# Bias filling shared between ScalarE and TensorE, small steps by pairs of groups, projection of a group in one stretch, and a new prologue in a relational graph layer with normalisation

## The diff under test

The biases of graphs 0 and 1 of a group are filled by ScalarE, those of graphs 2 and 3 by a TensorE matmul of 512 columns; group 0 is filled by VectorE and group 1 wholly by ScalarE. On TensorE the projection of a group is one stretch, followed by transposes and the aggregation of the previous group. In groups 0 to 11 the variance, the power and the shift are done for two groups at a time, and ScalarE normalises one graph of each group; the last four groups share the normalisation among the engines in another way. The prologue warms TensorE with passes over a matrix of ones, loads the bias on the other queue, takes the load of group 0 to ScalarE's queue, and holds the loads of x and adj until the weight is in.

```diff
...
-WARM_UP = 16
-FILLED = 2
+PAIRED = 12
 STEEP = 1024.0
 
-NORM_POOL = {LAST - 1: (), LAST: ()}
-NORM_ACT = {LAST - 1: (0, 1, 2, 3), LAST: ()}
-NORM_DVE = {LAST: (0, 1, 2, 3)}
+NORM_POOL = {LAST - 3: (0, 1, 2, 3), LAST - 2: (), LAST - 1: (), LAST: ()}
+NORM_ACT = {LAST - 3: (), LAST - 2: (0, 1, 2, 3), LAST - 1: (0, 1), LAST: (0, 1)}
+NORM_DVE = {LAST - 1: (2, 3), LAST: (2, 3)}
...
             return sum_ps[g % 2][:, span(graphs), :]
 
         def norm_pool(g):
-            return NORM_POOL.get(g, (0, 1, 2, 3))
+            return NORM_POOL.get(g, (0, 1, 2))
 
         def norm_act(g):
-            return NORM_ACT.get(g, ())
+            return NORM_ACT.get(g, (3,))
 
         def norm_dve(g):
             return NORM_DVE.get(g, ())
+        def unit(g, i=0):
+            return g // 2 + 1 if g < PAIRED else PAIRED // 2 + g - PAIRED + i + 1
+        def of_unit(tile, g, i=0):
+            if g < PAIRED:
+                return tile[:, g // 2 * 2:g // 2 * 2 + 2, :]
+            return tile[:, g:g + 1, span(parts(g)[i])]
...
             sp.dma_start(w_nat[:, 0, :], w_loop).then_inc(w_in, 16)
+            sp.dma_start(bias_f[:, 0, :], b_loop.partition_broadcast(128)).then_inc(bias_in, 16)
+            sp.dma_start(bias_f[:, 1, :], bg_loop.partition_broadcast(128)).then_inc(bias_in, 16)
...
-            load_x(0)
+            sp.wait_ge(w_in, 16)
             for g in range(1, AHEAD):
...
-            sp.wait_ge(o_dve, through(norm_dve, LAST) + 1)
+            sp.wait_ge(o_dve, through(norm_dve, LAST))
             store(LAST, parts(LAST)[1])
...
+            pool.memset(ones[:, :].bitcast(F32), 1.0).then_inc(ones_ready, 1)
             pool.memset(ident[:, :], 0.0).then_inc(ident_cleared, 1)
-            pool.memset(shares[:, :].bitcast(F32), 1.0 / HALF).then_inc(const_ready, 1)
-            pool.memset(minus_half[:, :], -0.5).then_inc(const_ready, 1)
+            pool.memset(minus_half[:, :, :], -0.5).then_inc(half_ready, 1)
             pool.wait_ge(ident_cleared, 1)
...
+            pool.wait_ge(half_ready, 1)
+            pool.memset(shares[:, :].bitcast(F32), 1.0 / HALF).then_inc(shares_ready, 1)
             pool.wait_ge(bias_in, 32)
...
+            def make_rstd(g, i=0):
+                pool.wait_ge(var_ready, unit(g, i))
+                half = minus_half[:, 0:2, :] if g < PAIRED else minus_half[:, 0:1, span(parts(g)[i])]
+                pool.tensor_tensor(of_unit(rstd, g, i), of_unit(var_eps, g, i), half, ALU.pow)\
+                    .then_inc(rstd_ready, 1)
...
             def normalise(g):
-                if norm_pool(g):
...
-            for g in range(GROUPS):
-                if g >= 1:
-                    normalise(g - 1)
+                pool.wait_ge(shift_ready, unit(g))
+                for b in norm_pool(g):
+                    ts = pool.tensor_scalar(rows[:, g, b, :], rows[:, g, b, :], rstd[:, g, b:b + 1],
+                                            shift[:, g, b:b + 1], ALU.mult, ALU.add)
+                ts.then_inc(o_pool, 1)
+            for g in range(0, PAIRED, 2):
                 make_rstd(g)
+                normalise(g)
+                normalise(g + 1)
+            make_rstd(LAST - 3)
+            normalise(LAST - 3)
+            make_rstd(LAST - 2)
+            make_rstd(LAST - 1)
+            make_rstd(LAST, 0)
+            make_rstd(LAST, 1)
...
+            def ones_into(bank):
+                return pe.matmul(bank, ones[:, :], ones[:, :].unsqueeze(1).broadcast_to([128, 4, 128]),
+                                 start=True, stop=True)
+            def touch_banks():
+                for i in range(4):
+                    mm = ones_into(hg_ps[i // 2][:, i % 2 * 2:i % 2 * 2 + 2, :, :].rearrange("p b a d -> p (b a) d"))
+                mm.then_inc(banks_touched, 1)
+            def keep_busy(i, n):
                 for _ in range(n):
-                    pe.transpose(hg_ps[0][:, 0, 0, :], ident[:, :], ident[:, :])
+                    ones_into(xT_ps[i][:, :].rearrange("p (b d) -> p b d", b=4))
 
             def transpose_x(g):
...
+            def add_bias(g):
+                if g == 2:
+                    pe.wait_ge(shares_ready, 1)
+                    pe.wait_ge(bias_step, 2)
+                pe.wait_ge(vals_ready, upto(g - 2))
+                pe.matmul(hg_ps[g % 2][:, 2:4, :, :].rearrange("p b a d -> p b (a d)"), shares[:, :],
+                          bias_rows[:, :, :].broadcast_to([128, 2, 2 * D]), start=True, stop=True,
+                          skip_group_check=True)
+            def project_hi(g, i):
+                for b in parts(g)[i]:
+                    for w in (wcat_hi, wcat_lo):
                         pe.matmul(hg_ps[g % 2][:, b, :, :], xT_hi[:, g % 2, b * N:(b + 1) * N], w[:, :, :],
-                                  start=clear and b % 2 == 0 and i == 0, stop=True, skip_group_check=True)
-            def project_lo(g, graphs):
-                for b in graphs:
+                                  start=False, stop=True, skip_group_check=True)
+            def project_lo(g, i):
+                for b in parts(g)[i]:
                     mm = pe.matmul(hg_ps[g % 2][:, b, :, :], xT_lo[:, g % 2, b * N:(b + 1) * N], wcat_hi[:, :, :],
                                    start=False, stop=True, skip_group_check=True)
-                return mm
...
+            pe.wait_ge(ones_ready, 1)
+            touch_banks()
+            keep_busy(0, 1)
             pe.wait_ge(ident_ready, 1)
-            keep_busy(WARM_UP)
             pe.wait_ge(wg_in, 16)
             pe.transpose(sum_ps[1][:, 0, :], wg_nat[:, 0, :], ident[:, :]).then_inc(wgT_done, 1)
             pe.wait_ge(w_in, 16)
             pe.transpose(sum_ps[0][:, 0, :], w_nat[:, 0, :], ident[:, :]).then_inc(wT_done, 1)
+            keep_busy(0, 1)
             pe.wait_ge(wgT_copied, 1)
-            pe.matmul(hg_ps[1][:, 0, 0, :], w_nat[:, 0, :], wgT[:, 0, :], start=True, stop=True)\
+            pe.matmul(xT_ps[1][:, 0:128], w_nat[:, 0, :], wgT[:, 0, :], start=True, stop=True)\
                 .then_inc(wprod_done, 1)
+            keep_busy(0, 1)
             transpose_x(0)
 
             pe.wait_ge(wlo_ready, 2)
-            pe.wait_ge(hi_ready, 1)
-            project_hi(0, range(GB), clear=True)
-            pe.wait_ge(lo_ready, 1)
-            project_lo(0, range(GB))
-            pe.wait_ge(bias_step, 2)
-            add_bias(0, start=False).then_inc(hg_done, 1)
-            transpose_x(1)
-            for s in range(2, GROUPS + 2):
-                p = s - 1
-                if p < GROUPS:
-                    if p >= 2:
-                        pe.wait_ge(vals_ready, upto(p - 2))
-                    if p < FILLED:
-                        add_bias(p, start=True)
-                    else:
-                        pe.wait_ge(bias_filled, p - FILLED + 1)
-                    pe.wait_ge(hi_ready, p + 1)
-                    project_hi(p, range(0, 2))
-                    pe.wait_ge(lo_ready, p + 1)
-                    mm = project_lo(p, range(0, 2))
-                    if p == LAST:
-                        mm.then_inc(hg_done, 1)
-                if s < GROUPS:
-                    transpose_x(s)
-                if p < LAST:
-                    project(p, range(2, 3))
-                aggregate(s - 2)
-                if p < LAST:
-                    project(p, range(3, 4)).then_inc(hg_done, 1)
-                if p == LAST:
-                    project(p, range(2, 4)).then_inc(hg_done, 1)
+            keep_busy(1, 2)
+            for g in range(GROUPS):
+                if g >= 2:
+                    add_bias(g)
+                pe.wait_ge(hi_ready, g + 1)
+                if g == 0:
+                    pe.wait_ge(first_filled, 2)
+                else:
+                    pe.wait_ge(bias_filled, g)
+                project_hi(g, 0)
+                if g == 0:
+                    transpose_x(1)
+                pe.wait_ge(lo_ready, g + 1)
+                project_lo(g, 0)
+                if g + 2 < GROUPS:
+                    transpose_x(g + 2)
+                if g >= 1:
+                    aggregate(g - 1)
+            project_hi(LAST, 1)
+            project_lo(LAST, 1)
+            aggregate(LAST)
...
-            act.dma_start(bias_f[:, 0, :], b_loop.partition_broadcast(128)).then_inc(bias_in, 16)
-            act.dma_start(bias_f[:, 1, :], bg_loop.partition_broadcast(128)).then_inc(bias_in, 16)
+            act.dma_start(rows[:, 0, :, :], x_g[0]).then_inc(x_in[0], 16)
...
+            def fill_bias(g):
+                if g == 1:
+                    act.wait_ge(banks_touched, 1)
+                    act.wait_ge(bias_in, 32)
+                else:
+                    act.wait_ge(vals_ready, upto(g - 2))
+                graphs = slice(0, GB if g == 1 else 2)
+                act.activation(hg_ps[g % 2][:, graphs, :, :].rearrange("p b a d -> p b (a d)"),
+                               bias_f[:, :, :].rearrange("p a d -> p (a d)").unsqueeze(1)
```

(229 more changed lines are left out.)

## The program it belongs to

```python
h = x @ W_loop.T
g = h @ Wg_loop.T
vals = (h + b_loop) * sigmoid(g + bg_loop)
s = einsum('bnm,bmd->bnd', (adj_t == 1), vals)
y = x + relu(s)
out = (y - mean(y)) / sqrt(var(y) + 1e-5)      # over the last axis
```

## The kernel as it stood

| | before |
|---|---|
| median of 3 runs | 70.09 us (69.82 to 70.22) |
| the profiled execution's own time | 70.34 us |
| its span in the trace | 68.6 us |
| TensorE matmuls busy | 55.7 us (81%) |
| VectorE busy | 50.4 us (74%) |
| ScalarE busy | 44.7 us (65%) |
| GpSimd busy | 43.0 us (63%) |
| chain that ended last: TensorE, VectorE, ScalarE, GpSimd | 72%, 12%, 4%, 4% |

### Profiler output for the unedited kernel

One profiled execution on the slowest core, in us unless ns is written; L12 is line 12 of the kernel. 1 busy time (PEld: TensorE's weight loads), 2 busy tenths in 40 slices (PEclk: granted clock), 3 DMA queues, 4 the chain that ended last, 5 costly groups with the idle time before them and its releaser, 6 DMA issues.

```text
span 68.6 us, 1324 instructions
## 1 busy us (share of the span) xinstructions
PE 55.7 (81%) x409; PEld 50.7 (74%) x409; DVE 50.4 (74%) x124; ACT 44.7 (65%) x87; POOL 43.0 (63%) x83
## 2 busy tenths in 40 slices
PE   1998598999999999999999999999999959532100
PEld 1995495989899999898989889898989849320000
DVE  0003503389999999899998999998999985799520
ACT  0712437698988898979797797979796880206200
POOL 5000600000898989879798989898797989895300
PEclk9999999999999999999999999999999999995555
DMA  0659999999306997989877999989324150505190
GB/s 0 182 143 276 307 290 291 284 296 276 102 0 179 272 245 231 281 234 271 251 192 223 260 299 275 264 245 275 103 64 137 25 153 0 153 2 151 53 253 0
DMA packets 25942, 12.92 MB, mean 189 GB/s; under 512 B 848, under 2 KB 25936, under 8 KB 25936
## 3 DMA queue, kind: packets, MB, share of 16 engines
q1 hardware_dynamic: 25232, 12.52, 67.0%
q10 hardware_dynamic: 704, 0.33, 1.7%
HBM read 8.65 MB, written 4.19 MB: 187 GB/s over the span
## 4 chain that ended last, share of the span: by engine, by line
PE 72%; DVE 12%; issue 4%; ACT 4%; POOL 4%; DVEq 0%; ACTq 0%; POOLq 0%
PE hg_ps L345 22%; PE sum_ps L365 22%; PE hg_ps L350 10%; PE xT_ps L332 10%; PE hg_ps L324 5%; DVE stats L570 3%; DVE vals L557 3%; POOL rstd L289 3%; DVE rows L563 2%; ACT gate L480 2%; ACT xT_hi L473 2%; PE hg_ps L376 1%; DVE var_eps L577 1%; DVE rows L592 1%; PE hg_ps L337 1%
## 5 line engine op out<-in xcount | busy, mean ns | idle before, releaser
L296 POOL TENSOR_SCALAR rows<-rows,rstd,shift 128x128 f32<-128x128 f32 x56 | 24.5, 453 | 4.2 <-DVE shift L583 4.2
L289 POOL TENSOR_TENSOR rstd<-var_eps,minus_half 128x4 f32<-128x4 f32 (+1 forms) x17 | 16.6, 974 | 10.3 <-DVE var_eps L577 9.4
L345 PE MATMUL hg_ps<-wcat_hi,xT_hi 128*128 128x256 f32 x64 | 20.2, 328 | 1.1 <-ACT xT_hi L473 1.0
L365 PE MATMUL sum_ps<-vals,mask 128*128 128x128 f32 x124 | 17.4, 282 | 2.8 <-DVE vals L557 1.8
L365 PEld LDWEIGHTS sum_ps<-vals,mask 128*128 128x128 f32 x124 | 15.1, 191 | 4.8 <-ACT mask L488 3.5
L345 PE MATMUL hg_ps<-wcat_lo,xT_hi 128*128 128x256 f32 x64 | 17.2, 281 | 0.0
L350 PE MATMUL hg_ps<-wcat_hi,xT_lo 128*128 128x256 f32 x64 | 15.0, 282 | 0.0
L480 ACT ACTIVATE gate<-hg_ps 128x512 f32<-128x512 f32 (+1 forms) x17 | 9.7, 573 | 7.3 <-PE hg_ps L350 7.1
L504 ACT ACTIVATE hg_ps<-bias_f 128x1024 f32<-128x1024 f32 x14 | 14.4, 1026 | 0.0
L549 DVE TENSOR_TENSOR xT_lo<-xT_ps,xT_hi 128x512 fp32r<-128x512 f32 x16 | 11.0, 685 | 4.5 <-ACT xT_hi L473 4.5
L345 PEld LDWEIGHTS hg_ps<-wcat_hi,xT_hi 128*128 128x128 f32 x64 | 12.1, 190 | 2.5 <-DVE wcat_lo L542 1.0
(11 more groups left out here) (38 smaller groups left out, 24.4 us busy)
## 6 DMA issues: line engine op xcount, KB each, us to landing
rows<-in_x SPq DMA_DIRECT2D x16, 256.0 KB, 5.1
adj_sb<-in_adj SPq DMA_DIRECT2D x16, 256.0 KB, 4.7
out<-rows SPq DMA_DIRECT2D x15, 256.0 KB, 2.8
out<-rows ACTq DMA_DIRECT2D x1, 128.0 KB, 2.1
out<-rows SPq DMA_DIRECT2D x1, 128.0 KB, 2.4
w_nat<-in_L_gnn_W_loop SPq DMA_DIRECT2D x1, 64.0 KB, 2.0
wg_nat<-in_L_gnn_Wg_loop ACTq DMA_DIRECT2D x1, 64.0 KB, 2.1
bias_f<-in_L_gnn_b_loop ACTq DMA_DIRECT2D x1, 64.0 KB, 4.5
```

Source lines behind the costliest of these rows:

```text
L289: pool.tensor_tensor(rstd[:, g, span(graphs)], var_eps[:, g, span(graphs)], minus_half[:, span(graphs)], ALU.pow).then_inc(rstd_ready, 1)
L296: ts = pool.tensor_scalar(rows[:, g, b, :], rows[:, g, b, :], rstd[:, g, b:b + 1], shift[:, g, b:b + 1], ALU.mult, ALU.add)
L345: pe.matmul(hg_ps[g % 2][:, b, :, :], xT_hi[:, g % 2, b * N:(b + 1) * N], w[:, :, :], start=clear and b % 2 == 0 and i == 0, stop=True, sk ...
L365: mm = pe.matmul(sums_of(g, graphs)[:, b - graphs[0], :], mask[:, g % MASKS, b, :], vals[:, g % VALS, b, :], start=True, stop=True)
```

## A guess before measuring

TensorE was taken to pace the kernel between 10 and 55 us, VectorE close behind. 70.1 - 0.3 (steady) - 1.2 (prologue) - 0.8 (tail) = 67.8, with 0.4 kept back for new waits: 68.2 us, range 66.6 to 70.2.

## Timing with the edit

The edit cost 39.7% of the run time.

The changed kernel takes 98.13 us (median of 4 runs, 97.38 to 99.17) against 70.16 us before: 1.397 times as long, 95% interval 1.385 to 1.410. The profiled execution took 99.17 us, its span is 96.9 us.

A forecast was written before the change was run, and what follows sets the result against it.

The forecast's parts named there:

- ScalarE's halved fill and GpSimd's paired powers: Steady part: both take time off engines that do not pace the kernel and only make waits rarer; no gain of their own.
- the switches between operations that it saves: TensorE, steady groups: projecting in one stretch saves two or three returns from other work, worth 0.2 to 0.3 us a group.
- The strongest way to the other side: TensorE: one stretch saves nothing, fourteen bias matmuls add 3.3 us, 71.4 us with the ends' 2.0 us; slower given 0.13.
- The steady pace: TensorE's time per group, 3.12 us before: about unchanged, 0 to 0.05 us better a group, at most 0.7 us in all.
- The prologue: Start: five passes at 0.235 us replace TensorE's 3.67 us warm-up; waits for bias rows and VectorE fills leave perhaps 1.2 us.
- The tail: End: other work fills VectorE's 1.12 us wait for GpSimd's power before the next-to-last shift, gaining about 0.8 us.

## Looking back

### Why the prediction was wrong

**The main cause.** The change makes the stores late, and the loads of later groups are issued behind the stores on the same queue. The load of x for group 8 left only after the store of group 0, at 27.00 us, so TensorE, ready at 26.2, stood still until 31.07; this came back every second group, and the granted clock fell to 0.50 or 0.51 behind each stop. With nothing changed but the loads issued 12 groups ahead instead of 8, the changed kernel took 70.25 us instead of 98.13: practically all of the 28 us lost. The kernel before did not change by that (70.07 us), and with its loads only 5 groups ahead it took 99.59 us.

**The step that failed.** The prediction said that ScalarE's halved fill and GpSimd's paired powers touch engines that do not set the pace and "only make waits rarer". It looked at how much these engines work, and they do work less. It did not follow when their results leave: a pair waits for its second group, ScalarE's share runs behind the pair, the store waits for both, and the next load waits behind the store. In the kernel before, the store of group 0 left at 20.12 us, in the changed one at 26.02, two steady groups later; eight groups ahead left no time for the 4.0 us that a load takes. With the pairs undone in groups 0 to 11 the kernel took 76.64 us.

Nor did it follow when x is asked for. It counted TensorE's new order only for the switches between operations that it saves; the same order transposes each group one group earlier. Before, x of group 8 had landed 4.8 us ahead of its transposes; the later store took 5.9 us from that margin, and the earlier asking 4.45 (26.22 against 30.67). By these numbers, as an estimate, the late stores alone would have cost about 1 us at the first stop and the new order alone nothing. No run put the old order back, so how they share the loss stays open; with the pairs undone TensorE still waited 7.4 us for x.

**The strongest way to the other side was the wrong one.** The prediction feared fourteen bias matmuls of 0.235 us on TensorE, 3.3 us together and 71.4 us in all. They cost nothing on balance: with the bias matmul a group takes 2.99 us, before 3.12.

**The steady pace.** The forecast of 0 to 0.05 us better a group had the mechanism right and the size low: 0.13 us a group. The bias matmul holds TensorE 0.32 us, not 0.235, but the twelve projection matmuls of a group hold it 1.42 us in one stretch (21.65 to 23.07), where in pieces they held it 1.89 (26.35 to 28.59, less 0.35 for the transposes between them). In fourteen groups the 0.13 are 1.8 us, which could not show while the loads came late.

**The prologue.** A gain of 1.2 us was expected. The first projection started at 7.29 us in the changed kernel against 8.11 before, 0.8 us earlier, but that was no fixed gain: it was 8.28 in the profile with loads 12 ahead and 7.43 in the one with GpSimd's order changed too. Its first fill of the biases could begin at 5.66, 6.32 and 5.80 us in these three, when the bias rows had landed. The five passes ahead of the weight transposes took 2.3 us (0.99 to 3.29), not 5 x 0.235 = 1.2.

**The tail.** 0.8 us were expected from other work in the place of VectorE's wait of 1.12 us for a power from GpSimd. In the changed kernel that wait had grown to 1.84 us, because GpSimd normalised two groups before it raised the next power, and a second of 0.67 us had come. With the loads early and the powers put ahead of these normalisations the kernel took 68.41 us, with the early loads alone 70.25; between the two profiles the last reduction moved by 2.42 us, 0.8 of them in the tail and 1.56 by a quicker start of that execution. So 68.41 beside the forecast sum of 68.2 us is in part luck: the steady pace gained 1.8 us where 0.3 were in the sum, the prologue less than its 1.2, and the changed kernel as written had neither its loads nor its tail in order.

**The clock.** TensorE's granted clock was 1.00 before the stop and 0.51, the lower level, in the 5.51 us behind it. With TensorE kept at work through the waits it stayed at 1.00 and the kernel took 90.29 us: about 8 us of the loss are the clock's, about 20 the waits' own. The Trainium skill, TensorE: Matmul & The Clock Gate, section "Loop structure matters more than you think", warns that matmuls behind a long wait for a DMA run cold; this trace agrees, with the 0.51.

The Trainium skill, Perfetto Trace Analysis, section "DMA Optimizations", suggests that one issuing engine for loads and another for stores may make sense. No run here separated them; here loads issued further ahead on the same queue took the waits away.

### What to carry to other kernels

Where a queue issues loads behind stores, the loads run ahead only as far as the stores are on time: follow each result to its store, and from there to the next load, before calling an engine off the path. Batching small steps saves their fixed cost and delays everything behind the first of the batch; count that delay in steps of the pipeline and compare it with how far the loads are ahead. Moving a read earlier in the consumer's order takes from the same margin. Where the data is never overwritten, as here with a place in SBUF for every group, a load need not wait for any store.

### What the runs showed of the hardware

A change of less than two groups in the margin of the loads costs more than the wait: a stop of 4.85 us was followed by 5.51 us at clock 0.51 for work that takes 2.99 at full clock.

The shorter prologue does not always keep the clock. In the profile with the pairs undone, granted clock was 0.50 between 9 and 11 us after TensorE had stood idle 0.85 us for x and 0.56 us for VectorE; in that of the change itself it was 1.00 there. In the profile with loads 12 ahead the first projection matmuls start 0.21 us apart, as they do at the lower level, though the granted clock reads 1.00; this stays open.
